# Foreign rows left out of the gathers of a graph-attention score pass, and a mixer's norms and key scaling moved from VectorE to ScalarE

**Profiler page.** The page is one execution under the profiler, slowest core; times in us unless marked ns, Lnnn a source line. Parts: engine busy times, 40 slices in busy tenths (PEclk is TensorE's granted clock), DMA queues, the critical chain, the costliest instruction groups (busy, mean ns, idle before and its releaser), DMA issues. The chain is left out here.

```text
span 2688.0 us, 50400 instructions
## 1 busy us (share of the span) xinstructions
PE 2053.3 (76%) x11356; PEld 1424.0 (53%) x11357; DVE 1812.8 (67%) x3157; ACT 866.2 (32%) x2796; POOL 1455.5 (54%) x1358
## 2 busy tenths in 40 slices
PE   8945666666666666665666679999987999969997
PEld 4523443443443344343344457777775556558886
DVE  6864677777777777777777878788878787441121
ACT  4530111101101111111111267777763555542221
POOL 4646556666566566566566237777766444113432
PEclk9976777777777777777777889999999999989999
DMA  6648888888888888888889958888864463375441
GB/s 217 224 149 258 272 283 285 282 295 285 287 286 289 288 284 289 287 283 289 291 281 288 248 206 291 280 280 276 281 216 136 143 224 132 120 275 181 167 159 61
DMA packets 388110, 649.78 MB, mean 242 GB/s; under 512 B 40234, under 2 KB 235950, under 8 KB 387924
## 3 DMA queue, kind: packets, MB, share of 16 engines
q1 hardware_dynamic: 200132, 277.43, 31.4%
q0 software_dynamic: 77824, 262.55, 31.1%
q10 hardware_dynamic: 110096, 109.07, 11.6%
HBM read 471.00 MB, written 178.83 MB: 242 GB/s over the span
## 5 line engine op out<-in xcount | busy, mean ns | idle before, releaser
L721 POOL DMA_INDIRECT s_kv<-kv_d,s_index x832 | 792.6, 953 | 528.7 <-issue 230.3
L867 PE MATMUL s_q_ps<-q,s_is_dst 128*128 x2496 | 426.5, 319 | 240.8 <-issue 217.0
L867 PEld LDWEIGHTS s_q_ps<-q,s_is_dst 128*128 128x128 bf16 x2496 | 262.0, 110 | 350.8 <-issue 279.0
L1362 PE MATMUL a_sum_ps<-a_w,a_is_dst 128*128 128x260 f32 x1760 | 403.1, 387 | 20.6 <-DVE sums L1333 11.9
L771 DVE TENSOR_TENSOR s_key<-s_kv,s_rel_ps 128x1024 f32<-128x1024 f32 x208 | 252.6, 1214 | 241.3 <-remote 233.4
L1275 POOL TENSOR_TENSOR a_w<-a_v,a_w 128x512 f32<-128x512 f32 x220 | 299.3, 1366 | 165.9 <-ACT a_w L1232 107.1
L1362 PEld LDWEIGHTS a_sum_ps<-a_w,a_is_dst 128*128 128x128 f32 x1760 | 328.0, 191 | 95.7 <-issue 25.1
L776 DVE TENSOR_TENSOR s_key<-s_key,s_q_ps 128x1024 f32<-128x1024 f32 x208 | 253.9, 1221 | 95.5 <-remote 76.2
L671 ACT COPY scores<-s_part 128x32 f32 (+1 forms) x104 | 22.6, 218 | 864.0 <-DVE s_part L781 716.2
L1248 ACT ACTIVATE a_w<-a_v,a_w 128x64 f32<-128x64 f32 x1100 | 285.7, 335 | 3.6 <-DMA a_v<-v_d 3.6
L1309 DVE SCALAR_TENSOR_TENSOR a_is_dst<-node_of,first_node,a_col_ps 128x256 f32<-128x256 f32 x440 | 208.6, 475 | 82.7 <-PE a_sum_ps L1362 64.9
(11 more groups left out here) (308 smaller groups left out, 2879.8 us busy)
## 6 DMA issues: line engine op xcount, KB each, us to landing
a_v<-v_d SPq DMA_DIRECT2D x440, 256.0 KB, 3.7
v_d<-s_kv ACTq DMA_DIRECT2D x208, 512.0 KB
s_local<-local_d SPq DMA_DIRECT2D x106, 256.0 KB
xh_d<-h_hid SPq DMA_DIRECT2D x24, 1024.0 KB, 7.5
s_kind<-type_d SPq DMA_DIRECT2D x212, 64.0 KB
s_kv<-kv_d,s_index POOLq DMA_INDIRECT x832
kv_d<-pkv SPq DMA_DIRECT2D x50, 256.0 KB, 2.0
wd<-in_L_ffn_Wd SPq DMA_DIRECT2D x8, 1024.0 KB, 11.9
```

What stands on the lines that cost most here:

```text
L721: nc.gpsimd.indirect_dma_start(out=kv[:, g * GROUP + b, :], out_offset=None, in_=R["kv"], in_offset=bass.IndirectOffsetOnAxis(ap=index[:, ...
L867: ins = nc.tensor.matmul(q_ps[b][:, u, :], is_dst[:, h, e], M["q3"][:, bass.ds(regs[g % GROUPS * GROUP + u], 1), j, :] .rearrange("p a c - ...
L1362: ins = nc.tensor.matmul(sum_ps[(g * PAIRS + k) % BANKS][:], is_dst[:, g % WRING, 2 * k + u, :], w[:, g % WRING, 2 * k + u, :], start=(u = ...
```

**Timings so far.**

- time, median of 3 runs: 2431.22 us (2427.8 to 2438.0)
- span of the profiled execution: 2688.0 us
- score pass in the profile: about 310 to 1500 us
- busy over the span: PE 2053.3 (76%), DVE 1812.8 (67%), ACT 866.2 (32%), POOL 1455.5 (54%) us
- DMA over the span: 649.78 MB, mean 242 GB/s

**Computes.**

```python
# edge attention, H = 4 heads, D = 64
mod_k = K[src] + 0.2 * rel[:, None, :]
scores = jnp.einsum('ehd,ehd->eh', Q[dst], mod_k) / D ** 0.5
seg_max = jax.ops.segment_max(scores, dst, num_segments=N)
ex = jnp.exp(scores - seg_max[dst])
w = ex / denom[dst]
agg = jax.ops.segment_sum(w[:, :, None] * V[src], dst, num_segments=N)

# mixer, 8 heads of 64
k = _inst_norm_lastdim(k)        # (t - mean) * rsqrt(var + EPS)
v = _inst_norm_lastdim(v)
dots = jnp.einsum('bhnd,bhne->bhde', k, v)
```

**Patch.** In the tile stage a slot that is not of its tile's block gets a source index raised by 2^20. The score pass's gathers get a bound, and an index above it loads nothing: the buffer's row keeps what it held. In the first ring such indices are set to row 0 instead, so that each buffer holds numbers. In the mixer, ScalarE squares keys and values head by head, each with its sum, in sixteen operations of 64 columns in place of two of 512, and VectorE's reduction over both goes. The scaling of the keys goes from one VectorE operation of 512 columns to eight of ScalarE with 64 columns.

```diff
@@ -40,6 +40,7 @@
 IT_COLS = ITEMS // IT_ROWS
 EROWS, ECOLS = 125, 800
 BIG = 1.0e38
+FOREIGN = 1 << 20
 
 
 class Steps:
@@ -508,14 +509,15 @@
             st.settle()
             dve.wait_ge(S["gathered"], 16 * TS_COLS)
             wide = lambda x: x[:, :, None].broadcast_to([TS_ROWS, TS_COLS, P])
-            nc.vector.tensor_scalar(src_f[:], field(0), 0.0, None, ALU.max).then_inc(S["src_set"], 1)
+            st.mark(nc.vector.tensor_copy(src_f[:], field(0)))
             dve.wait_ge(S["dst_set"], 1)
             nc.vector.tensor_tensor(local[:], dst_f[:], wide(blk_node), ALU.subtract).then_inc(S["local_set"], 1)
             dve.wait_ge(S["local_set"], 1)
 
             then(nc.vector.scalar_tensor_tensor(out=low[:], in0=local[:], scalar=-float(P - 1), in1=local[:], op0=ALU.add,
                                                 op1=ALU.mult))
-            then(nc.vector.tensor_scalar(valid[:], low[:], 0.0, -float(1 << 20), ALU.is_gt, ALU.mult))
+            then(nc.vector.tensor_scalar(valid[:], low[:], 0.0, -float(FOREIGN), ALU.is_gt, ALU.mult))
+            nc.vector.tensor_tensor(src_f[:], src_f[:], valid[:], ALU.subtract).then_inc(S["src_set"], 1)
             nc.vector.tensor_tensor(by_tile(M["segment"]), dst_f[:], valid[:], ALU.add).then_inc(S["seg_set"], 1)
 
             for b in (2, 3):
@@ -526,6 +528,9 @@
             dve.wait_ge(S["seg_set"], 1)
             dve.wait_ge(S["cleared"], 1)
             dve.wait_ge(S["back"], 4)
+            then(nc.vector.scalar_tensor_tensor(out=M["src"][:, 0:RING // 2, :], in0=M["src"][:, 0:RING // 2, :],
+                                                scalar=float(FOREIGN // 2), in1=M["src"][:, 0:RING // 2, :],
+                                                op0=ALU.is_lt, op1=ALU.mult))
 
         @block.scalar
         def _(act):
@@ -598,7 +603,7 @@
         v_out = [sem(f"s_v_out{g}") for g in range(RING)]
         xnt_in = sem("s_xnt_in")
         names = ("index_ready key_added onehot_ready rel_done qr_done qr_free reduced part_used steps "
-                 "mk_done mv_done sq_ready mvs_ready ss_ready rr_ready vkv_ready skv_ready rkv_ready mks_ready "
+                 "mk_done mv_done squared mvs_ready rr_ready vkv_ready skv_ready rkv_ready mks_ready "
                  "dots_done dots_added dots_zeroed")
         S = {n: sem("s_" + n) for n in names.split()}
         row = lambda ap, n: ap[bass.ds(n, 1), :].broadcast_to([P, HALF * P])
@@ -673,18 +678,33 @@
 
             def squares(n):
                 act.wait_ge(S["mk_done"], n)
+                act.wait_ge(S["rr_ready"], n - 1)
                 act.wait_ge(S["dots_done"], n)
-                nc.scalar.activation(mks, mk_ps[:], ACT.Square).then_inc(S["sq_ready"], 1)
+                for hd in range(MH):
+                    at = slice(hd * MD, (hd + 1) * MD)
+                    nc.scalar.activation(mks[:, at], mk_ps[:, at], ACT.Square, accum_out=ss[:, hd:hd + 1]
+                                         ).then_inc(S["squared"], 1)
                 act.wait_ge(S["mv_done"], n)
-                nc.scalar.activation(mvs, mv_ps[:], ACT.Square).then_inc(S["sq_ready"], 1)
+                for hd in range(MH):
+                    at = slice(hd * MD, (hd + 1) * MD)
+                    nc.scalar.activation(mvs[:, at], mv_ps[:, at], ACT.Square, accum_out=ss[:, MH + hd:MH + hd + 1]
+                                         ).then_inc(S["squared"], 1)
 
             def values(n):
-                act.wait_ge(S["ss_ready"], n)
+                act.wait_ge(S["squared"], n * 2 * MH)
                 nc.scalar.copy(mvs, mv_ps[:]).then_inc(S["mvs_ready"], 1)
 
             def deviation(n):
                 act.wait_ge(S["vkv_ready"], n)
                 nc.scalar.activation(skv[:], vkv[:], ACT.Sqrt).then_inc(S["skv_ready"], 1)
+
+            def scale_mk(n):
+                act.wait_ge(S["rkv_ready"], n)
+                act.wait_ge(S["dots_done"], n)
+                for hd in range(MH):
+                    at = slice(hd * MD, (hd + 1) * MD)
+                    nc.scalar.activation(mks[:, at], mk_ps[:, at], ACT.Copy, scale=rkv[:, hd:hd + 1]
+                                         ).then_inc(S["mks_ready"], 1)
 
             def turn(i, more):
                 for b in range(2):
@@ -697,6 +717,7 @@
                     deviation(n)
                     scores(2 * b, i)
                     store(at[2], i, more)
+                    scale_mk(n)
                     store(at[3], i, more)
                     scores(2 * b + 1, i)
 
@@ -719,7 +740,8 @@
                     pool.nop(nofuse=True)
                     for b in range(GROUP):
                         nc.gpsimd.indirect_dma_start(out=kv[:, g * GROUP + b, :], out_offset=None, in_=R["kv"],
-                                                     in_offset=bass.IndirectOffsetOnAxis(ap=index[:, g, b:b + 1], axis=0)
+                                                     in_offset=bass.IndirectOffsetOnAxis(ap=index[:, g, b:b + 1], axis=0),
+                                                     bounds_check=PBLK * P - 1, oob_is_err=False
                                                      ).then_inc(gathered[g], 16)
 
         @block.vector
@@ -739,24 +761,15 @@
 
             def norms(n):
 
-                dve.wait_ge(S["sq_ready"], n * 2)
-                nc.vector.tensor_reduce(ss[:], mixed[:].rearrange("p j (h d) -> p (j h) d", d=MD), AX_X, ALU.add
-                                        ).then_inc(S["ss_ready"], 1)
-                dve.wait_ge(S["ss_ready"], n)
+                dve.wait_ge(S["squared"], n * 2 * MH)
                 nc.vector.tensor_scalar(rr[:], ss[:], 1.0 / MD, EPS, ALU.mult, ALU.add).then_inc(S["rr_ready"], 1)
                 dve.wait_ge(S["rr_ready"], n)
                 nc.vector.tensor_tensor(vkv[:], rr[:, 0:MH], rr[:, MH:], ALU.mult).then_inc(S["vkv_ready"], 1)
 
             def scale_mk(n):
                 dve.wait_ge(S["skv_ready"], n)
+                dve.wait_ge(S["mks_ready"], (n - 1) * MH)
                 nc.vector.reciprocal(rkv[:], skv[:]).then_inc(S["rkv_ready"], 1)
-                dve.wait_ge(S["rkv_ready"], n)
-
-                dve.wait_ge(S["dots_done"], n)
-                nc.vector.tensor_tensor(mks.rearrange("p (h d) -> p h d", d=MD),
-                                        mk_ps[:].rearrange("p (h d) -> p h d", d=MD),
-                                        rkv[:, :, None].broadcast_to([P, MH, MD]), ALU.mult
-                                        ).then_inc(S["mks_ready"], 1)
 
             def group(i, g):
                 h, n, b = g // 2, i * RING + g, g % 2
@@ -813,7 +826,7 @@
             at_block = [pe.alloc_register(f"s_at{u}") for u in range(SLOTS)]
 
             def dots(n):
-                pe.wait_ge(S["mks_ready"], n)
+                pe.wait_ge(S["mks_ready"], n * MH)
                 pe.wait_ge(S["mvs_ready"], n)
                 for j in range(MH // 2):
                     pair = slice(j * P, (j + 1) * P)
```

**Forecast.** The prediction took transfers to bound the score pass, with VectorE next. From 2431 us it took 30 for skipped rows and added back 11 for ScalarE's chain and tile-stage operations: 2412 us, range 2360 to 2460.

**Effect.** The kernel now needs 1.0% more time.

| | before | after |
|---|---|---|
| time, median | 2431.89 us (2427.8 to 2438.0) | 2456.05 us (2454.53 to 2457.53) |
| ratio, 95% interval | | 1.0103 (1.0085 to 1.0121) |
| span of the profiled execution | 2429.3 us (second trace) | 2455.3 us |

The kernel became 1.0% slower, 24 us. The trace ahead of the prediction came from an execution 257 us slower than the timed ones, in which transfers ran slower, so the kernel after is compared with a second trace of the unchanged kernel, whose span agrees with the timed runs.

The account below looks back on a forecast made before the run.

Parts of the forecast that it names:

- transfers bound the pass, and DVE comes next: Score pass, half of the span: DMA engines busy 0.89 of the time at 286 GB/s, VectorE 774.85 of 1040 us.
- The sum: Whole kernel: 2431 us, less 30 for skipped rows, plus 11 taken back, gives 2412 us.
- The 30 us forecast for the skipped rows: Score pass gathers: 6,496 rows, 13.3 MB, 46 us at 286 GB/s; about half in end tiles where VectorE's pace takes over.
- The 11 us taken back: Score pass: ScalarE's squares and scaling ahead of value stores that gathers wait for, and two more tile-stage operations, cost 11 us.
- VectorE's saved 1.9 us per block: Mixer: reduce of 1208 ns and scaling of 691 ns leave VectorE, 99 us over 52 blocks; most goes into waits.
- The two more operations of the tile stage: Tile stage: two added operations, counted within the 11 us taken back, without a size of their own.
- The forecast way to the other side: Score pass: VectorE stands 1.5 us longer per block, skipped rows give nothing, about 2474 us; slower by over 0.5% had 0.23.

**Why the prediction was wrong.**

The forecast was 2412 us, about 19 us faster; the kernel became 24 us slower. The main cause: the score pass is paced by GpSimd issuing 832 gathers (indirect loads of 128 rows each), and the bound that lets a gather skip rows makes each take 998 ns instead of 946. 832 times 52 ns is 43 us. With the bound alone and every row still loaded, the kernel took 2471.4 us against 2431.83, ratio 1.0161. Skipping then gave back 17 us, and the whole change ended at 2456.05.

- **That "transfers bound the pass, and DVE comes next": this step failed.** It was read from the trace then in hand, whose span was 257 us above the timed runs, with transfers at 286 GB/s and VectorE waiting on "remote" events. That excess lay in the score pass: the gathers started from 195.9 (so the pass begins there, and not at about 310 us) to 1503.2 us, 1307 us against 1044 in a second trace of the unchanged kernel. In the second trace, whose span agrees with the timed runs, transfers run at 359 GB/s and GpSimd's gathers follow each other with nothing between them but a fixed 0.3 us. With gathers of half the bytes the DMA share fell to 0.84, and the gathers took the same 1044 us. Whether transfers set the pace in that slower execution no run decides.
- **The sum had no term for GpSimd.** The trace in hand could have priced the pacing. From 310 to 1350 us GpSimd was busy 628.37 of 1040 us; with a gap of 0.3 us counted ahead of each of its 661 operations that is 80%, more than VectorE's 75%. And 832 gathers at 1.25 us each make 1040 us, while the stretch from first to last gather, 1307 us, less the excess of 257 is 1050 us: if the excess lay there, the timed pass had hardly room for anything else. For the price of a bound the same trace had only a hint. The tail of the kernel has both kinds of indirect transfer; they stand in the view by source line as a plain gather and a scatter with a bound:

```profile
L1953 POOL DMA_INDIRECT e_xh<-xh_d,near x56: 937/946/1014, 2403.5 to 2623.1; - x56
...
L1961 POOL DMA_INDIRECT out<-e_res,token x56: 985/987/1040, 2439.4 to 2676.2; - x56
```

  41 ns apart; times 832 that is 34 us, against a measured 41.7 us on the stretch from first to last gather. But the two also differ in direction, and eight gathers of edge data without a bound took 987 ns (median) in the same trace, so these rows alone could not tell a bound's price from that of another kind of transfer. Adding the bound alone did: 946 to 998 ns.
- **The 30 us forecast for the skipped rows: the bytes were right, the worth was not.** 13.3 MB less were moved, as counted, and the skipping gave back 17 us. The rows inside the tiles, 6.35 MB, returned nothing that can be measured: with the mixer left on VectorE, the kernel took 2456.54 us when only the slots past the last edge were skipped, and 2454.72 when the foreign rows inside the tiles were skipped too. Only the end gained: the last key add comes 4.3 us behind the last gather instead of 24.8.
- **The 11 us taken back, mostly for the longer ScalarE chain: wrong, the chain costs nothing that can be measured.** With only the mixer's norms and scaling moved to ScalarE, and the gathers as before, the kernel took 2432.84 us, ratio 1.0006 (0.9996 to 1.0016). The pieces were near their estimates: 238 and 260 ns for a square of 64 columns (245 estimated), 326 ns for a scaling (335). They overlap, so the sixteen squares pass in 3.4 us and the eight scalings in about 1.7.
- **That most of VectorE's saved 1.9 us per block goes into waits: right that it brings nothing, but not because of these waits.** In the 600 us after the change VectorE waited 14.4 us for the squares, 21.5 us for TensorE's products of keys and values and 35.6 us for the query that TensorE spreads. GpSimd still showed hardly any wait of its own. VectorE has spare time in GpSimd's rhythm: with only the mixer's part of the change it was busy 504.83 us instead of 561.39 and did the same 119 key adds. By busy share VectorE (94%) stood far above GpSimd (76%) in the unchanged kernel, and still GpSimd set the pace: its share leaves out the 0.3 us ahead of every gather.
- **The two more operations of the tile stage (which makes the gathers' indices ahead of the pass) stood in the same 11 us; they cost about 3.1 us.** From the first use of the edge data to the first gather it took 10.6 us before (185.5 to 196.1) and 13.7 after (186.2 to 199.9): the source rows' transposes now wait for the validity mask and a subtraction. The remaining 0.7 us of the later start lie ahead of that stage.
- **The forecast way to the other side (a pass paced by VectorE, 2474 us) was a slower outcome by the wrong mechanism.** There VectorE's longer waits made the loss; with only the mixer's part changed no loss was measured, and the bound on the gathers made it. The time, 2456.05, lies within the forecast's 2360 to 2460 us by luck: the move has the other sign, and what caused it had no term in the sum.

The Trainium skill, "DMA: Bandwidth & Descriptors", section "SWDGE vs HWDGE vs iDMA", says that for transfers issued by GpSimd "a Q7 core runs C++ to compute the descriptor bytes". The traces agree as far as they show it: halving the row left the gather at 946 ns, and the bound on the index added 52 ns. "Perfetto Trace Analysis", section "DMA Instruction — SWDGE (GPSIMD)", of the Trainium skill adds that the recorded end is that of the descriptors, not of the data. Here too: a gather after the change is 998 ns long on GpSimd, and lands a median of 6.3 us after its issue.

**What to carry to other kernels.**

When one engine issues many small transfers, add its busy time and the fixed gap of each issue, and set the sum against the stretch before believing that bytes or arithmetic pace it: here 832 times 1.25 us was the pass. Saving bytes by a feature that lengthens every issue is a loss as long as the issuing engine paces; price such a feature by adding it alone; a row of the same kernel that already uses it gives a first hint. And compare the profiled span with the timed median first: where they differ by a tenth, the waits of that trace may not be those of the timed runs.

**What the hardware showed that was not expected.**

- The bound costs 52 ns of a gather (946 to 998 ns median) whether rows are skipped or not; the shortest gather with it, 994 ns, is the same in all four kernels that have it.
- Skipping rows took away bytes but no packets. GpSimd's queue has 77,824 packets in both kernels, with 262.55 MB before and 249.27 after, and 3,233 more of all packets are under 512 bytes.
- A DMA share of 1.01 was no proof of a limit: with 109 MB less it fell to 0.84 and the time did not fall.
- The sum that a square delivers is an operation of its own in the trace, 223 to 247 ns long, but overlapped: a square with its sum came about every 0.2 us.
